# Taking the filler matmuls out of the gaps of a four-layer image kernel

**Profile.** The page is one execution under the profiler, slowest core; times in us unless marked ns, Lnnn a source line. Parts: engine busy times, 40 slices in busy tenths (PEclk is TensorE's granted clock), DMA queues, the critical chain, the costliest instruction groups (busy, mean ns, idle before and its releaser), DMA issues.

```text
span 141.8 us, 3369 instructions; the slowest of 8 cores (138.2 to 141.8 us)
## 1 busy us (share of the span) xinstructions
PE 129.0 (91%) x1334; PEld 106.1 (75%) x1334; DVE 69.5 (49%) x234; ACT 70.6 (50%) x219; POOL 24.1 (17%) x53
## 2 busy tenths in 40 slices
PE   7579999999299997999999998999999999997993
PEld 7477988666186886999687996798767676896992
DVE  0230867897527754004330545085799787663001
ACT  4314368699246831425154401536859976911430
POOL 7133700100000006701700002530010000004000
PEclk9969999999959999999999999999999999999999
DMA  4999999999500000000000000000000000000001
GB/s 73 183 250 186 230 262 243 234 199 210 128 0 5 5 0 0 5 0 0 0 0 0 5 0 0 0 5 0 2 2 2 5 0 5 5 0 0 5 0 56
DMA packets 4964, 8.16 MB, mean 58 GB/s; under 512 B 348, under 2 KB 3548, under 8 KB 4756
## 3 DMA queue, kind: packets, MB, share of 16 engines
q1 hardware_dynamic: 4948, 7.94, 25.8%
HBM read 7.74 MB, written 0.20 MB: 56 GB/s over the span
## 4 chain that ended last, share of the span: by engine, by line
PE 76%; DVE 13%; issue 3%; DMA 3%; POOL 3%; SPq 1%
PE ps L496 10%; PE ps L522 10%; PE ps L635 8%; PE ps L414 6%; PE ps L628 6%; PE ps L166 5%; PE ps L463 5%; PE ps L542 3%; PE ps L575 3%; PE ps L213 3%; DMA constants_and_vectors<-in_start 3%; POOL L_ln_rstd L202 3%; DVE neg_max L752 2%; PE ps L507 2%; DVE probs L758 2%
## 5 line engine op out<-in xcount | busy, mean ns | idle before, releaser
L833 ACT ACTIVATE probs<-ps,neg_max 112x196 f32<-112x196 f32 (+1 forms) x62 | 26.2, 439 | 10.9 <-DVE neg_max L752 10.7
L166 PE MATMUL ps<-idle_operand 128*128 128x128 f32 x156 | 22.5, 297 | 1.1 <-DVE idle_operand L1114 1.1
L522 PE MATMUL ps<-constants_and_vectors,probs 112*98 112x112 f32 (+1 forms) x124 | 18.9, 276 | 3.8 <-issue 2.7
L166 PEld LDWEIGHTS ps<-idle_operand 128*128 128x128 f32 x156 | 21.1, 211 | 1.7 <-DVE idle_operand L1114 1.1
L752 DVE TENSOR_REDUCE neg_max<-ps 112x2 f32<-112x392 f32 (+2 forms) x32 | 17.4, 548 | 9.2 <-PE ps L496 7.0
L496 PE MATMUL ps<-L_k_win,q_img 124*112 124x196 f32 x96 | 20.7, 347 | 0.4 <-issue 0.4
L522 PEld LDWEIGHTS ps<-constants_and_vectors,probs 112*98 112x98 f32 (+1 forms) x124 | 12.4, 130 | 10.0 <-issue 4.8
L496 PEld LDWEIGHTS ps<-L_k_win,q_img 124*112 124x112 f32 x96 | 15.6, 185 | 2.4 <-issue 2.4
L758 DVE TENSOR_SCALAR probs<-probs,inv 112x196 f32<-112x196 f32 (+1 forms) x62 | 17.0, 314 | 0.1
L202 POOL TENSOR_TENSOR L_ln_rstd<-L_ln_rstd,exponent 128x2 f32<-128x2 f32 x5 | 3.5, 701 | 72.6 <-DVE L_ln_rstd L197 72.6
L341 ACT COPY probsT<-ps 98x448 f32<-98x448 f32 (+1 forms) x24 | 13.3, 560 | 2.2 <-PE ps L522 2.0
(11 more groups left out here) (103 smaller groups left out, 176.1 us busy)
## 6 DMA issues: line engine op xcount, KB each, us to landing
L_w<-in_L_conv_mlp_w SPq DMA_DIRECT2D x4, 576.0 KB, 16.3
L_rel_pos<-in_L_rel_pos SPq DMA_DIRECT2D x2, 882.0 KB, 12.5
L_w_qkv<-in_L_conv_qkv_w SPq DMA_DIRECT2D x2, 432.0 KB, 9.8
L_w_proj<-in_L_proj SPq DMA_DIRECT2D x2, 288.0 KB, 14.0
vectors_along_channels<-in_along SPq DMA_DIRECT2D x1, 480.0 KB, 11.9
L_k_win<-in_key_onehot SPq DMA_DIRECT2D x2, 171.5 KB
dft<-in_dft SPq DMA_DIRECT2D x1, 288.0 KB, 13.0
idft<-in_idft SPq DMA_DIRECT2D x1, 288.0 KB, 12.7
```

The costliest lines, as they stand in the source:

```text
L166: nc.tensor.matmul(ps[:, bank, 0:128], idle[:, :], idle[:, :], start=True, stop=True)
L522: mm = nc.tensor.transpose(PT[u][:, at:at + q], probs[0:q, u % RING, t, HALF * k:HALF * k + HALF], start[0:q, 0:q])
L833: ex = nc.scalar.activation(probs[0:q, s % RING, t, :], S[s % 3][0:q, t, :], ACT.Exp, bias=neg_max[0:q, s % RING, t:t + 1], accum_out=sums ...
```

**Starting point.**

| | before |
|---|---|
| device time, median of 3 (lowest to highest) | 144.24 us (143.2 to 144.37) |
| span of the profiled execution, slowest core | 141.8 us |
| spans of the 8 cores | 138.2 to 141.8 us |
| mean granted TensorE clock, by core | 0.975 to 1.000 |
| TensorE busy | 129.0 us, 91% |
| of it filler (L166), 156 records | 22.5 us on TensorE alone |
| VectorE, ScalarE, GpSimd busy | 69.5, 70.6, 24.1 us |
| share of the chain that ended last: TensorE, VectorE | 76%, 13% |

**Reference program.**

```python
x = _L0_conv_ref(x, ...)   # window attention (14 x 14, 12 heads, relative positions), then an MLP (192 -> 768 -> 192, gelu)
x = _L1_conv_ref(x, ...)   # norm, 192 -> 12, h * sigmoid(1.702 h), 12 -> 192
x = _L2_conv_ref(x, ...)   # rfft2, two block-diagonal complex layers, softshrink, irfft2
x = _L3_conv_ref(x, ...)   # as L0, with weights of its own
```

```python
def _ln(x, g, b):
    mu = jnp.mean(x, axis=-1, keepdims=True)
    var = jnp.mean(jnp.square(x - mu), axis=-1, keepdims=True)
    return (x - mu) * jax.lax.rsqrt(var + EPS) * g + b
```

**Patch.** All calls of `keep_warm` but the first one, of eleven, go. Nothing else is changed: the products, their order, the buffers and the waits stay.

```diff
@@ front_pe (both attention layers)
                 for t in range(TILES):
                     N1.transposes_pe(pe, t)
-                keep_warm(3, REL_BANKS[1])
                 N1.wait_saved(pe)
@@ mlp_pe (both attention layers)
                 projection(pe, 1, [QUADS - 1]).then_inc(proj_done, 1)
-                keep_warm(8, IDLE_BANK)
                 for t in range(TILES):
                     N2.transposes_pe(pe, t)
-                keep_warm(3, IDLE_BANK)
                 N2.wait_saved(pe)
@@ bottleneck, pe_part
-                keep_warm(10, IDLE_BANK)
                 for t in range(TILES):
                     N.transposes_pe(pe, t)
-                keep_warm(4, IDLE_BANK)
                 N.wait_saved(pe)
...
                 mm.then_inc(h_product, 1)
-                keep_warm(5, IDLE_BANK)
                 pe.wait_ge(gated, 1)
@@ fourier, pe_part
                 pe.wait_ge(negated, 1)
-                keep_warm(3, IDLE_BANK)
                 pe.wait_ge(y_before, TILES)
...
                 for c in range(2):
-                    keep_warm(3, IDLE_BANK)
                     pe.wait_ge(shr, c + 1)
...
                     mm.then_inc(tr, 1)
-                keep_warm(2, IDLE_BANK)
                 pe.wait_ge(sT, 2)
@@ the program of TensorE
                 F["pe"](pe)
-                keep_warm(9, 5)
                 for part in ("front_pe", "attention_pe", "mlp_pe"):
                     A3[part](pe)
```

**Predicted.** TensorE was taken as the bound, partly with filler. Clock losses of 6.5 us less 1.2 us given back made 5.3 us net, taken as 4.3 us slower: 148.5 us, range 145.0 to 151.5.

**Effect.** Run time went up by 12.8%.

The kernel became slower by an eighth: 161.88 us (median of 7, 160.1 to 162.35) against 143.93 us (median of 7, 143.2 to 144.61). The ratio is 1.128, with a 95% interval of 1.121 to 1.136. The ratios in this document leave out executions in which one die was over 1% longer than the other at a lower clock, and are given only where enough others are left; medians and ranges take in all executions. The profiled execution took 160.1 us; its slowest core, core 6, spans 158.3 us.

What follows compares the result with a forecast made beforehand.

Steps and rivals of the forecast that it cites:

- 1 us off for gaps that would bring none: Whole kernel: not every gap brings a clock fall on the slowest core, so net loss taken as 4.3 us, not 5.3.
- the length of a spell: Behind three later norms: about 3.4 us at half clock per fall, costing 1.2 us each, 3.6 us for three.
- all the clock: Clock falls around the four later norms, with slower bottleneck and Fourier products: 6.5 us lost together.
- The bottleneck and Fourier layer: Transposes lose 0.35 us, two bottleneck products 0.8 us, Fourier products up to 1.7 us: some 2.9 us.
- The first front: First layer's front: removing filler that runs at half clock gives back an estimated 0.4 us.
- The fillers that outlast their gap: Given back: 0.3 us at the Fourier product's start, 0.4 in the first layer's front, 0.1 at five places: 1.2 us.
- The strongest way to the other side: Gaps of 2.6 us leave the clock full, only the 1.2 us gain remains: 143.0 us; no separate chance given.

**Why the prediction was wrong.**

**What it foresaw.** That the kernel is bound by TensorE's clock where the fillers stood, that the clock falls around each of the four open gaps of about 2.6 us ahead of the later norms' transposes, and that this costs more than the fillers do. In the profiled execution there was a spell (a stretch of time without a break at half clock) at all four norms on all eight cores; the prediction had taken 1 us off for gaps that would bring none. Not every fall lies in its gap. On the slowest core the third came 3 us ahead of it, in the Fourier layer's last products (88.2 us, the gap begins at 91.2), and the others 0.3 to 1.2 us behind the end of theirs (the one in the bottleneck at 71.2 us, its transposes start at 69.96). The forecast was 148.5 us, within 145.0 to 151.5; the kernel took 161.88 us.

**The main cause of the outcome** is time at half clock. On the slowest core it rose from 6.8 to 54.6 us. Each stretch of the program in which the clock was lower took longer, by 20.7 us in all, and the second attention, at clock 1.00 in both kernels, took 28.36 us in both. That it is the clock and not the filler's place in the queue was shown by changing only its shape: 32 x 32 fillers, as many and in the same places, gave 162.97 us, and 96 x 96 fillers gave 144.36 us, the time of before.

**The step that failed** is the length of a spell. The prediction took 3.4 us for each fall, from the one spell that the first front showed, and so 1.2 us of loss for each of three. It charged half of a short stretch and let the clock come back by itself. In the trace before, six records of dense filler stood right behind the transposes of that spell, and the change takes these out too:

```profile
8.74 1.49 PE L166 MATMUL ps<-idle_operand 128*128 128x128 f32 x6
```

Without them the spells were 6.8 us in the two MLPs (13.67 to 16.60 us and 13.64 to 16.68 us: 2.9 and 3.0 us each in place of 1.2), and from the Fourier layer's last products into the second front 20.5 us (12.95 to 19.69 us: 6.7 us in place of 1.2). On the other seven cores that last spell was 10.2 to 20.5 us. For all the clock the prediction had 6.5 us; the five stretches from the first MLP on, the second attention left out, grew by 17.7 us.

**How far the missing filler explains the length.** In the second front it does in large part: with only the six filler matmuls behind the fronts' transposes put back, the second front took 14.18 us and its spell was 10.2 us on every core, and the kernel took 156.1 us. In the first front it does on average: in the three kernels that have its three fillers of 128 x 128 the time at half clock there was 3.0 us on average over 24 cores and above 3.4 us on three of them; in the three that lack them it was 6.8 us, and above 3.4 us on 14 of 24. A kernel that leaves out the fillers ahead of the transposes and keeps all others took 152.02 us. In its first MLP, with the gap of 2.5 us open and the three fillers behind the transposes in, two cores had no spell, five had 3.4 us and one 6.8 us; in the changed kernel all eight had 6.8 us. In the second MLP it isn't shown: there five cores of that kernel still had 6.8 us. What else sets the length stays open. On core 5 of the trace before, the first front had a spell of 6.8 us even with its fillers. So the price of recovery was read from a single spell, at a place where what was to be removed helped the recovery, and such spells differ from core to core.

**The bottleneck and Fourier layer** were put at 2.9 us and lost 5.0 (1.0 and 4.0). The Fourier layer needed the short fillers at its own waits: with only the fillers ahead of the norms' transposes put back it still took 14.31 us at clock 0.74, with only the others in place 10.66 us at clock 1.00.

**The first front** was booked as a gain of 0.4 us, since filler at half clock stood in its way. It lost 3.0 us between the slowest cores (19.58 to 22.58 us), and 2.8 us on average over all eight: there the spell became 10.2 us on the slowest core, and none to 13.7 us on the others. The prediction had seen the half clock there and yet took its three fillers for pure delay. A part of the 3.0 us is chance, as one kernel's cores differ by more than that.

**The fillers that outlast their gap** were worth little. In the clearest place, from the bottleneck to the Fourier layer, TensorE started 0.31 us behind VectorE's last add before and 0.15 us after, about half of the 0.3 us forecast; the other places, and so the 1.2 us for all of them, weren't measured by themselves.

**A gain nobody forecast** is 4.1 us in the first attention (32.48 to 28.35 us). Before, TensorE stood still there for 1.3 to 2.7 us on seven of the eight cores, waiting for nothing that the profile shows, and resumed at 36.9 to 39.1 us. On core 0:

```profile
39.14 0.42 PE L522 MATMUL ps<-constants_and_vectors,probs 112*98 112x112 f32 x1 [2.70 <-issue]
```

On five cores the clock fell in the stall or within 1 us behind it. After, no core has this stall. Coming early through the first front is needed for it: the one core of before without it began the attention at 21.5 us, the others by 19.6 us. But it isn't enough. Two cores of the changed kernel began at 19.3 and 19.5 us and didn't stall, while with the six fillers put back behind the fronts all eight, which began by 19.9 us, did, for 0.2 to 3.0 us. In the five kernels with fillers at that place, of whatever shape, it came on 29 cores and always ahead of the same record; in the three without them it came on one of 24 cores, 0.6 us long and a few products later. So taking these fillers out also took away the stall, and a stall that depends on how many instructions stand ahead of it suggests that TensorE waited for its instructions to be loaded. No run tested that.

**The strongest way to the other side**, that gaps of 2.6 us leave the clock at full, didn't happen on any core. The risk lay further out on the same side: that the clock doesn't come back under the kernel's own products. The range had no room for it.

The Trainium skill, in "TensorE: Matmul & The Clock Gate", section "What's actually happening", says that "the default state is throttled, and activity releases the throttle". In these traces the clock reads 1.00 from the first instruction on, so a throttled start isn't seen. The second half of the sentence is the useful one here, as six filler records ahead of the second front's products ended its spell sooner: the question is not only what makes the clock fall, but what work there is to raise it. The table of the same section has two states, 1.2 and 2.4 GHz. The half-microsecond windows agree: those inside a spell show 0.50, those outside 1.00. The section "HAM oscillation — how this bites in real kernels" of the same page of the Trainium skill describes a kernel that throttles again behind every wait, there of 3 to 5 us, and pays each time. Here all eight cores had a spell at all four norms, with gaps of 2.5 to 2.6 us.

**What to carry to other kernels.**

Before taking filler out, or judging a gap, price both the fall of the clock and the recovery, and read the recovery only from a place where the work that stays, and not the filler, brings the clock back. Filler has to be work that brings the clock up, and being busy isn't enough: with 32 x 32 fillers TensorE was busy for 94% of the span and the kernel ran as slow as without filler, while 96 x 96 and 128 x 128 held the clock alike. A spell read on one core is a sample: look at all cores. If filler has to be cut, do it place by place and look at the granted clock of each stretch. The 35 filler matmuls ahead of the transposes alone gave 149.54 us and the 32 others alone 152.02 us, where both gave 143.93 us and neither 161.88 us; and six of them, three behind each front's transposes, were worth 5.8 us (161.88 to 156.1).

**What was not expected of the hardware.**

- The clock stayed at half for up to 20.5 us, 13 us of them with TensorE busy without a break, mostly on the 96 x 96 and 96 x 32 products of the second front. On the same core it came back at the end of 5.5 us of the first MLP's 96 x 128 products. It isn't the products alone: over the eight cores the spell into the second front was 10.2, 13.7 or 20.5 us with the same instructions.
- Sparse work matters too: gaps of only 0.5 to 1.1 us in the bottleneck and Fourier layer brought the clock down (0.74 over the Fourier layer) when no filler stood in them.
- Fillers of 32 x 32 were worth nothing to the kernel's time (162.97 us), fillers of 96 x 96 as much as the full array (144.36 us), though all stream 128 columns and multiply zeros.
- TensorE stalls with no releaser in the first attention, for up to 3.0 us, always ahead of the same record where the first front has its fillers (29 cores of five kernels), and goes on between 36 and 40 us. On core 0 of the kernel before, the transfers end at about the same time (249 GB/s from 36.0 to 36.5 us, 20 GB/s from 38.0 to 38.5 us, and the stall ends at 39.1 us). On core 0 of the changed kernel they end then too (178 and 26 GB/s in the same windows), and TensorE doesn't stall. So the transfers alone don't cause it; whether they have a part in it wasn't tested.
